# An attention and FFN layer on one core: the prologue's loads, key spreads and first max units in another order

### What does this kernel compute?

```python
q, k, v = (x @ W.T + b for W, b in ((Wq, bq), (Wk, bk), (Wv, bv)))       # (4, 1024, 16 heads, 8)
scores = einsum('bqhd,bkhd->bhqk', q, k) / sqrt(8) + alibi_bias          # (4, 16, 1024, 1024)
attn = softmax(scores)
x = layernorm(x + einsum('bhqk,bkhd->bqhd', attn, v).reshape(4, 1024, 128) @ Wo.T + bo)
x = layernorm(x + mxfp4_quant(x, delta_act) @ mxfp4_quant(Wf, delta_w).T + bf)
```

### Which lines change?

The loads, the turning of the weights and tokens, the spreads and the first max units get a new order, and fillers are added:

- The DMA queue of ScalarE loads the identity, Wq, Wk, Wv, Wo and then the two small delta tensors; before, the identity was on SyncE's queue and the deltas stood between Wk and Wv. SyncE loads the tokens of batch 0 in two halves with a semaphore each, and issues the spread matrices only when the second half has landed.
- TensorE turns Wq and Wk as soon as they are there, then the token halves, then Wv and Wo. VectorE copies the turned weights ahead of the scaling of the FFN weight instead of behind it. ScalarE copies the turned tokens ahead of the tanh and exp of the deltas.
- The spread of the first pair of key heads begins with the bias rows and the two higher parts, before the lowest part is there; the lowest part follows when VectorE has made it. The first max unit (two matmuls) stands between the two halves of the second pair's spread, the second one behind them.
- `stay_warm` is a float32 matmul of 128 columns into a bank that is overwritten next; six are issued among the spreads.

```diff
--- before.py
+++ after.py
@@ -38,8 +38,8 @@
 TINY = 1e-30
 
 
-W_FACTOR, W_TURNED, W_ROUNDER = 7, 9, 11
-Q_REST, Q_MID, Q_LOW, K_REST, K_MID, K_LOW = 13, 14, 15, 17, 18, 19
+QK_TURNED, VO_TURNED, W_FACTOR, W_ROUNDER = 2, 3, 10, 12
+Q_REST, Q_MID, Q_LOW, K_REST, K_MID, K_LOW = 14, 15, 16, 18, 19, 20
 WF_STEPS = 5
 EDGE_ROWS = 2 * BIAS_ROWS + 1
 WARM_UP = 12
@@ -248,7 +248,8 @@
             return psum[:, 4 + turn % 3, :]
 
 
-        w_loaded = sem("w_loaded")
+        qk_loaded, vo_loaded = sem("qk_loaded"), sem("vo_loaded")
+        x_first = [sem(f"x_first{i}") for i in range(2)]
         consts_loaded = sem("consts_loaded")
         x_loaded = sem("x_loaded")
         stack_loaded = [sem(f"stack_loaded{i}") for i in range(SLOTS)]
@@ -288,7 +289,7 @@
         q_placed, k_placed = sem("q_placed"), [sem(f"k_placed{i}") for i in range(HEAD_PAIRS)]
         wf_pool, wf_turned, wf_split = sem("wf_pool"), sem("wf_turned"), sem("wf_split")
 
-        W_LOADS, CONST_LOADS = 16 * 5, 16 * 4
+        CONST_LOADS = 16 * 4
         ROW_EXPS = HALVES * EXPS
 
         LAST_READY = B - 1
@@ -300,8 +301,8 @@
         def _(sp):
             def load_x(nb):
                 if isinstance(nb, int) and nb == 1:
-                    sp.wait_ge(xT_ready, 1)
-                elif not (isinstance(nb, int) and nb == 0):
+                    sp.wait_ge(xT_ready, 2)
+                else:
 
 
                     sp.wait_ge(scores_ready, (nb - 1) * ROW_EXPS)
@@ -437,11 +438,14 @@
                   .then_inc(res_free, 16)
 
 
-            load_x(0)
-            sp.dma_start(idf[:, :], ident_f).then_inc(w_loaded, 16)
+            for n in range(2):
+                tokens = slice(n * L // 2, (n + 1) * L // 2)
+                sp.dma_start(x_in[:, n * KT // 2:(n + 1) * KT // 2, :], x[0, tokens, :].rearrange("(t p) d -> p t d", p=128))\
+                  .then_inc(x_first[n], 16)
             sp.dma_start(wf, Wf).then_inc(wf_loaded, 16)
             sp.dma_start(bias_cols[:, 0:1], bq.rearrange("(p o) -> p o", o=1)).then_inc(bias_loaded, 16)
             sp.dma_start(bias_cols[:, 1:2], bk.rearrange("(p o) -> p o", o=1)).then_inc(bias_loaded, 16)
+            sp.wait_ge(x_first[1], 16)
             sp.dma_start(spread_sb[:, :, :, :, :], spread).then_inc(spread_loaded, 16)
             sp.dma_start(edge_spread_sb[:, :, :], edge_spread).then_inc(spread_loaded, 16)
             sp.dma_start(edge_sb[:, :, :], edge_rows).then_inc(spread_loaded, 16)
@@ -583,7 +587,7 @@
 
             def turn_x(nb, dst, n):
 
-                pe.wait_ge(x_loaded, 16 * (nb + 1))
+                pe.wait_ge(x_loaded, 16 * nb)
                 for t in range(KT // 2):
                     mm = nc.tensor.transpose(dst[:, t * 128:(t + 1) * 128], x_in[:, n * KT // 2 + t, :], idf[:, :])
                 mm.then_inc(xT_ready, 1)
@@ -643,17 +647,25 @@
             pe.wait_ge(warm_ready, 1)
             for _ in range(WARM_UP):
                 keep_warm(3)
-            pe.wait_ge(w_loaded, W_LOADS)
-            for n in range(4):
+            pe.wait_ge(qk_loaded, 16 * 3)
+            for n in range(2):
                 mm = nc.tensor.transpose(psum[:, 0, n * 128:(n + 1) * 128], w_in[:, n, :], idf[:, :])
             mm.then_inc(prep_w, 1)
             for n in range(2):
-                turn_x(0, psum[:, 4 + n, :], n)
-            pe.wait_ge(prep_v, W_TURNED)
+                pe.wait_ge(x_first[n], 16)
+                for t in range(KT // 2):
+                    mm = nc.tensor.transpose(psum[:, 4 + n, t * 128:(t + 1) * 128], x_in[:, n * KT // 2 + t, :], idf[:, :])
+                mm.then_inc(xT_ready, 1)
+            pe.wait_ge(vo_loaded, 16 * 2)
+            for n in range(2, 4):
+                mm = nc.tensor.transpose(psum[:, 1, n * 128:(n + 1) * 128], w_in[:, n, :], idf[:, :])
+            mm.then_inc(prep_w, 1)
+            pe.wait_ge(prep_v, QK_TURNED)
             for n in range(2):
                 project(0, psum[:, 6 + n, :], n, 0, q_ready)
             for n in range(2):
                 project(0, psum[:, 2 + n, :], n, 1, k_ready)
+            pe.wait_ge(prep_v, VO_TURNED)
             for n in range(2):
                 project_values(0, psum[:, 4 + n, :], n)
             pe.wait_ge(prep_wf, 1)
@@ -665,39 +677,64 @@
                 return nc.tensor.matmul(psum[:, bank + n, :], spread_sb[:, own, hp, part, :],
                                         parts[0:HPS * HD, part, cols], start=(part == 0), stop=False)
 
+            def spread_low(n, part):
+
+                return nc.tensor.matmul(psum[:, 2 + n, :], spread_sb[:, 1, 0, part, :],
+                                        k_parts[0:HPS * HD, part, n * 512:(n + 1) * 512], start=False, stop=(part == 2))
+
             def spread_edge(own, hp, n, bank):
 
                 cols = slice(n * 512, (n + 1) * 512)
                 return nc.tensor.matmul(psum[:, bank + n, :], edge_spread_sb[:, own, :], edge_sb[:, hp, cols],
                                         start=False, stop=True)
 
+            def stay_warm(bank):
+
+                nc.tensor.matmul(psum[:, bank, 0:128], wT[:, 0, :], wT[:, 1, :], start=True, stop=True)
+
+            def spread_whole(own, hp, bank, n):
+
+                for part in range(3):
+                    spread_part(own, hp, n, bank, part)
+                spread_edge(own, hp, n, bank).then_inc((q_spread, k_spread)[own], 1)
+
+            def lead_max(m):
+                for kh in range(2):
+                    max_half(0, m // PAIRS, m % PAIRS, kh)
+
+            stay_warm(0)
             pe.wait_ge(spread_loaded, 16 * 3)
             pe.wait_ge(wf_turned, 1)
             pe.wait_ge(q_high0, 2)
             pe.wait_ge(prep_v, Q_LOW)
-            for hp, bank in ((0, 0), (1, 6)):
-                for n in range(2):
-                    for part in range(3):
-                        spread_part(0, hp, n, bank, part)
-                    spread_edge(0, hp, n, bank).then_inc(q_spread, 1)
+            for n in range(2):
+                spread_whole(0, 0, 0, n)
+            for n in range(2):
+                stay_warm(6 + n)
+                spread_whole(0, 1, 6, n)
             pe.wait_ge(k_high0, 2)
+            pe.wait_ge(prep_v, K_MID)
+            for n in range(2):
+                stay_warm(2 + n)
+                nc.tensor.matmul(psum[:, 2 + n, :], edge_spread_sb[:, 1, :], edge_sb[:, 0, n * 512:(n + 1) * 512],
+                                 start=True, stop=False)
+                for part in range(2):
+                    spread_low(n, part)
             pe.wait_ge(prep_v, K_LOW)
-            for hp, bank in ((0, 2), (1, 4)):
-                if hp == 1:
-                    pe.wait_ge(v_copied, 2)
-                for n in range(2):
-                    for part in range(3):
-                        spread_part(1, hp, n, bank, part)
-                    spread_edge(1, hp, n, bank).then_inc(k_spread, 1)
-            for m in range(LEAD):
-                if m == 0:
-                    pe.wait_ge(q_placed, 2)
-                    pe.wait_ge(k_placed[0], 2)
-                if m == 2:
-                    pe.wait_ge(q_placed, 4)
-                    pe.wait_ge(k_placed[1], 2)
-                for kh in range(2):
-                    max_half(0, m // PAIRS, m % PAIRS, kh)
+            for n in range(2):
+                spread_low(n, 2).then_inc(k_spread, 1)
+            pe.wait_ge(v_copied, 2)
+            stay_warm(4)
+            spread_whole(1, 1, 4, 0)
+            pe.wait_ge(q_placed, 2)
+            pe.wait_ge(k_placed[0], 2)
+            lead_max(0)
+            spread_whole(1, 1, 4, 1)
+            lead_max(1)
+            pe.wait_ge(q_placed, 4)
+            pe.wait_ge(k_placed[1], 2)
+            for m in range(2, LEAD):
+                lead_max(m)
 
             def batch_row(b, first, last):
                 nb, tb = b + 1, b - 1
@@ -827,11 +864,13 @@
                 nc.scalar.activation(heads_sb[:, h % 2, :], head_sum, ACT.Identity).then_inc(heads_copied, 1)
 
 
+            act.dma_start(idf[:, :], ident_f).then_inc(qk_loaded, 16)
             for n, w in enumerate((Wq, Wk, Wv, Wo)):
-                act.dma_start(w_in[:, n, :], w).then_inc(w_loaded, 16)
-                if n == 1:
-                    act.dma_start(deltas[:, 0:NBLK], dw).then_inc(small_loaded, 16)
-                    act.dma_start(deltas[:, NBLK:NBLK + 1], da.partition_broadcast(128)).then_inc(small_loaded, 16)
+                act.dma_start(w_in[:, n, :], w).then_inc((qk_loaded, vo_loaded)[n // 2], 16)
+            act.dma_start(deltas[:, 0:NBLK], dw).then_inc(small_loaded, 16)
+            act.dma_start(deltas[:, NBLK:NBLK + 1], da.partition_broadcast(128)).then_inc(small_loaded, 16)
+            for n in range(2):
+                copy_xT(0, psum[:, 4 + n, :], n)
             act.wait_ge(small_loaded, 16 * 2)
             nc.scalar.activation(tanhs[:, :], deltas[:, :], ACT.Tanh, scale=4.0).then_inc(prep_act, 1)
             act.wait_ge(prep_act, 1)
@@ -839,8 +878,6 @@
```

(15 more changed lines are left out.)

### What does the profiler show before the change?

One profiled execution on the slowest core, in us unless ns is written; L12 is line 12 of the kernel. 1 busy time (PEld: TensorE's weight loads), 2 busy tenths in 40 slices (PEclk: granted clock), 3 DMA queues, 4 the chain that ended last, 5 costly groups with the idle time before them and its releaser, 6 DMA issues.

```text
span 753.4 us, 12311 instructions
## 1 busy us (share of the span) xinstructions
PE 682.9 (91%) x4465; PEld 164.2 (22%) x4465; DVE 670.5 (89%) x799; ACT 585.2 (78%) x1118; POOL 194.0 (26%) x350
## 2 busy tenths in 40 slices
PE   8889999999999999999899999999899998899751
PEld 4112212222222221222222221222211221122120
DVE  5598999999999999999999999999999999996387
ACT  4108888888888888888888888888888888888820
POOL 2400030302012413550142414450132113330513
PEclk9558999999999999999999999999999999999975
DMA  2740003323132103342051103342051100000401
GB/s 68 179 112 2 16 15 100 95 59 79 39 78 69 47 16 99 99 92 66 16 127 53 42 17 100 99 99 57 17 119 45 44 2 16 17 15 16 119 22 28
DMA packets 39497, 45.13 MB, mean 60 GB/s; under 512 B 7935, under 2 KB 22406, under 8 KB 39437
## 3 DMA queue, kind: packets, MB, share of 16 engines
q1 hardware_dynamic: 38572, 44.09, 21.8%
q10 hardware_dynamic: 864, 0.27, 0.2%
HBM read 21.60 MB, written 22.74 MB: 59 GB/s over the span
## 4 chain that ended last, share of the span: by engine, by line
PE 47%; DVE 44%; issue 3%; ACT 3%; DMA 2%; POOL 0%; ACTq 0%; POOLq 0%; DVEq 0%
DVE neg_max L925 38%; PE psum L577 18%; PE psum L523 17%; PE psum L561 5%; ACT probs L878 2%; PE psum L594 2%; DVE stats L971 1%; PE psum L613 1%; PE psum L665 1%; DVE denom L944 1%; PE psum L633 1%; DMA denom<-head_outputs 1%; PE psum L602 1%; DMA head_outputs<-heads_sb 1%; DMA deltas<-in_da 1%
## 5 line engine op out<-in xcount | busy, mean ns | idle before, releaser
L925 DVE TENSOR_REDUCE neg_max<-psum 128x1 f32<-128x1024 f32 x512 | 605.8, 1216 | 43.6 <-PE psum L523 39.2
L878 ACT ACTIVATE probs<-psum 128x512 f32<-128x512 f32 x1024 | 536.4, 602 | 114.8 <-PE psum L561 114.3
L523 PE MATMUL psum<-k_stack,q_stack 51*128 51x512 bf16 x1024 | 313.6, 395 | 31.7 <-DVE neg_max L925 19.3
L561 PE MATMUL psum<-q_stack,k_stack 53*128 53x512 bf16 x1024 | 332.3, 386 | 10.1 <-ACT probs L878 6.0
L577 PE MATMUL psum<-probs,v_stage 128*32 128x512 f32 x2048 | 273.2, 606 | 0.0
L523 PEld LDWEIGHTS psum<-k_stack,q_stack 51*128 51x128 bf16 x1024 | 61.5, 95 | 357.6 <-DVE neg_max L925 272.7
L1240 POOL TENSOR_TENSOR shift_parts<-neg_max,zeros 128x16 bf16<-128x16 f32 x32 | 7.0, 220 | 399.3 <-DVE neg_max L925 399.1
L561 PEld LDWEIGHTS psum<-q_stack,k_stack 53*128 53x128 bf16 x1024 | 72.7, 93 | 102.9 <-ACT probs L878 96.1
L577 PEld LDWEIGHTS psum<-probs,v_stage 128*32 128x32 f32 x2048 | 40.5, 108 | 68.5 <-issue 58.4
L1267 POOL TENSOR_TENSOR v_stage<-v_full,bias_all 128x32 f32<-128x32 f32 x128 | 27.1, 251 | 7.9 <-DVE k_parts L1132 7.9
L827 ACT ACTIVATE heads_sb<-psum 128x512 f32<-128x512 f32 x32 | 19.1, 597 | 4.1 <-PE psum L577 3.4
(11 more groups left out here) (112 smaller groups left out, 294.8 us busy)
## 6 DMA issues: line engine op xcount, KB each, us to landing
head_outputs<-heads_sb SPq DMA_DIRECT2D x32, 256.0 KB, 2.0
q_stack<-query_rows SPq DMA_DIRECT2D x30, 192.0 KB, 4.6
k_stack<-key_rows_scratch SPq DMA_DIRECT2D x30, 192.0 KB, 6.0
query_rows<-q_parts SPq DMA_DIRECT2D x18, 256.0 KB
key_rows_scratch<-k_parts SPq DMA_DIRECT2D x18, 256.0 KB
x_in<-in_x SPq DMA_DIRECT2D x4, 512.0 KB, 4.5
x_res<-in_x SPq DMA_DIRECT2D x4, 512.0 KB, 6.9
numer<-head_outputs SPq DMA_DIRECT2D x3, 512.0 KB, 4.7
```

What stands on the lines that cost most here:

```text
L523: mm = nc.tensor.matmul(max_slot(k)[:, kh, :], q_stack[rows, slot, head // 2, q0:q0 + 128], k_stack[rows, slot, head // 2, kh * 512:(kh + ...
L561: nc.tensor.matmul(ring(exp_turn(h, 2 * k + n)), k_stack[rows, slot, head // 2, kt * 128:(kt + 1) * 128], q_stack[rows, slot, head // 2, q ...
L878: nc.scalar.activation(probs[:, k, n, :], ring(exp_turn(h, 2 * k + n)), ACT.Exp)\
L925: nc.vector.tensor_reduce(neg_max[:, h % 2, column:column + 1], max_slot(k), op=ALU.max, axis=AX.XY, negate=True).then_inc(max_taken, 1)
```

### What were the times without the change?

| | |
|---|---|
| time, median of 3 runs | 755.88 us (753.87 to 756.63) |
| profiled execution | 755.23 us, span 753.4 us |
| VectorE busy | 670.5 us (89%) |
| TensorE busy | 682.9 us (91%) |
| ScalarE busy | 585.2 us (78%) |
| chain that ended last | TensorE 47%, VectorE 44% (38% of it the neg_max reductions) |

### Did it help?

Change in run time: +0.39%.

The changed kernel takes 759.68 us (median of 20 runs, 758.52 to 762.05); the kernel before, run beside it, 756.80 us (median of 20). The ratio is 1.0039, with a 95% interval of 1.0025 to 1.0054: slower by 0.4%.

A forecast was written before the change was run, and what follows sets the result against it. Bound by one chain: VectorE splits, TensorE spreads, then neg_max reductions. Earlier splits 0.7 us plus the shorter stretch behind them 4.6 us gave 5.3 us, 755.9 to 750.6 us; range 748.0 to 754.6.

The forecast's parts named there:

- the second term of the sum: Between the keys' last low part and the first reductions: 3.4 to 6.3 us won, taken as 4.6.
- The splits begin 0.7 us earlier, although the deltas come later: Prologue: VectorE's splits start 0.7 us earlier; tanh moves from 6.41 to about 7.4 us, making weight scaling the gate.
- Behind the last low part of the keys only one low matmul, a copy, one spread and a pair of max matmuls remain: Before the first reduction: the 8.3 us stretch shrinks to an estimated 2 us at full clock, 3.5 at half.
- At half clock the second spread opens a gap of about 1.4 us between the max units: After the first max unit: at half clock the second spread opens another gap of about 1.4 us.
- The clock decides between 3.4 and 6.3 us: Behind the splits: gain 3.4 to 6.3 us; granted clock falls there, 0.93 to 0.50, fillers not known to hold it.
- The other side: Query spreads: TensorE idles, clock falls early, sixteen matmuls take about 7 us, not 3.5; 756.5 us; chance of slower 0.04.

The follow-up runs named there:

- the first four experiments: Changed kernel without fillers, 754.05 us; kernel before plus fillers, 761.17; new order of loads alone, 757.48; changed kernel without fillers, part spreads over 128 partitions, 751.25.

### Why was the prediction wrong?

The prediction was 750.6 us, 5.3 us faster; the change is 0.4% slower (759.68 against 756.80 us). The main cause is the six filler matmuls among the spreads: without them the kernel takes 754.05 us, 0.44% less than the kernel before; with them alone added to the kernel before, it takes 0.36% more; with all six moved into TensorE's idle time ahead of the spreads, it takes 754.02 us. The forecast is a ratio of 0.993 to the kernel before, the result 1.004; 0.8 of the 1.1% between them is the fillers (1.0039 with them, 0.9956 without), the rest is what the new order gives less than forecast.

The step that failed is the second term of the sum: 4.6 us won between the last low part of the keys and the first reductions. There the profiled execution of the changed kernel lost 4.2 us. Before, 8.27 us passed from the low part to a row of reductions without a gap; in the changed kernel 10.93 us passed (18.26 to 29.19 us), and then a gap of 1.56 us. The forecast put two things at nothing without a reason, the wait for TensorE and the time of the fillers. Step by step:

- *The splits begin 0.7 us earlier, although the deltas come later.* Right: 11.17 instead of 11.90 us, and VectorE's scaling of the FFN weight became the gate, as forecast. The tanh moved from 6.41 to 7.62 us, against 7.4 forecast, but that this number came close is partly luck. The deltas landed at 6.9 us, 3.3 us after their issue at 3.59, and the tanh then waited until ScalarE had copied the turned tokens, which the change puts ahead of it. The loads alone made the kernel 0.18% faster (interval 0 to 0.36%).
- *Behind the last low part of the keys only one low matmul, a copy, one spread and a pair of max matmuls remain, 2 us at full clock and 3.5 at half.* The size was right, the start was not. Without fillers the time from the first low matmul (there are two) to the first reduction is 3.76 us at half clock (20.36 to 24.12), and 2.14 us at full clock in the kernel whose part spreads read all 128 partitions. But the forecast counted what depends on the low part as if TensorE stood free when that part arrives. TensorE works its list in order, and when the part was ready at 18.26 us it still had the last query spread, six earlier key matmuls and three fillers ahead of the low ones; these began at 24.60 us, 6.3 us later. Without fillers they still began 2.1 us after the part was ready. Then the chain is TensorE's list and not VectorE's splits. The trace of the kernel before had shown that there was no room: TensorE's last query matmul ended there at 19.51 us, behind the last low part at 18.99:

```profile
19.13 0.38 PE L671 MATMUL psum<-edge_sb,edge_spread_sb 7*128 7x512 bf16 x1
```

- *The fillers had no price in the sum.* They were weighed only as something that might hold the clock. On the chain of the changed kernel, five of them take 3.24 us, and by the trace without them they delay the first exponential by 5.1 us (58.83 against 53.75 us). Of the rest, some 1.3 us come from the spreads that they push out of the time at full clock, where four spread matmuls take 0.87 us, into the time at half clock, where the same four take 1.71 us without fillers; some 0.5 us come from the spreads behind a filler, each about 0.1 us longer. The fillers did not hold the clock: it fell at 18.2 us with them and at 18.7 us without.
- *At half clock the second spread opens a gap of about 1.4 us between the max units.* Right: 1.56 us with the fillers, 1.55 us without. Without fillers the first reduction comes 3.1 us earlier than in the kernel before (24.12 against 27.26 us) and half of that is given back in this gap; the first exponential gains 1.56 us.
- *The clock decides between 3.4 and 6.3 us.* Both ends were too high, mostly by the wait for TensorE: without fillers, by the same sum with the gap taken off, the stretch gave 0.8 us at half clock and 3.4 us at full clock. But the clock does matter that much. With the part spreads over all 128 partitions and no fillers, the clock stayed at full speed to 25.4 us and the first exponential came at 51.21 us, 4.1 us before that of the kernel before; the kernel took 751.25 us, 0.97% less than the kernel before.
- *The other side: the clock falls during the query spreads, the key spreads queue behind them, 756.5 us.* The queue behind the query spreads was the right danger, and the clock did fall during them, at 18.2 us, when three of the four were done. That idle time brings the fall was not borne out: after 1.39 us of idle time ahead of the spreads the clock fell at 18.7 us in the kernel without fillers, and stayed at full speed to 25.4 us in the one whose part spreads read 128 partitions. The time was too low by the fillers.

The Trainium skill, page "TensorE: Matmul & The Clock Gate", section "Part 1: The HAM clock gate", says that the hardware sets the clock "based on how busy the PE has been recently". Here that does not tell the two cases apart: TensorE is busy for 4.00 of 4.00 us from 16 to 20 us in the changed kernel, with its fillers and without them, where the clock falls, and in the kernel with spreads over 128 partitions, where it stays.

### What carries over to other kernels?

Before a chain of dependences is shortened, read what the engine that serves it has queued at that moment: work brought forward in an engine's list helps only if the engine is idle there, and a filler there is as dear as any other instruction. Put matmuls that are only there for the clock into time in which TensorE waits, and look in the windows whether the granted clock really changes; here the number of partitions that the real matmuls read moved it, and the fillers among them did not. A time that the prologue gains arrives at the end almost whole when the rest is one saturated pipeline: from the first exponential to the end all these kernels took 697.9 to 699.1 us.

### What did the runs show of the hardware?

Without fillers the clock fell to half at 18.7 us, while TensorE had been busy since 14.80 us without a break with matmuls that read 32 and 7 partitions; it stayed at full speed through the same list of matmuls, to 25.4 us, when three of four read 128. One pair of kernels shows this, with one trace each; the mean granted clock of all their executions agrees (0.950 to 0.953 in the nine of the first, 0.959 in the six of the second). What the hardware counts is left open.

The moment of the fall is not fixed. In the profiled executions of the kernels whose part spreads read 32 partitions it lies between 1.2 us (the loads alone, 16.4 against a start of the spreads at 15.24) and 4.9 us (the fillers ahead, 20.4 against 15.55) behind the first spread. The times of the kernel before go with the mean granted clock: among its 26 executions beside the first four experiments the time goes from 755.4 us at 0.952 to 761.4 us at 0.943, while the kernel with spreads over 128 partitions stays between 751.1 and 752.2 us at 0.959. Whether those executions differ in the moment of the fall or in how long the clock then stays low is not shown, since one execution of each kernel was profiled; for the same reason the verdicts above rest on the ratios.
